# Attention and a low-rank feed-forward on eight cores: P x V behind seven projections, halo tables between weight quarters, feed-forward closes with a lag of three

## What was changed

In the attention units, `av` (P x V) of an odd unit stood between the unit's scores and its filler. Now up to seven filler matmuls (or five of the seven output-projection matmuls in the last units) are issued first, then `av`, then the rest. The cos/sin tables of the halo are loaded behind the first quarter of weight block 1 and not behind all four, with a semaphore of their own; the own-token tables and the edge mask come behind the last quarter, and each own rope waits for them. In the first column block of the feed-forward, tile tt - 3 is closed behind tile tt, where it was tile tt - 1, and VectorE's additions follow in that order.

```diff
+AVMID = 7
+CLOSELAG = 3
@@ tensor_program, loop over units
                 scores(u)
                 lo, hi = FILL_AT[u], FILL_AT[u + 1]
                 if u % 2 == 1 and u >= AVLAG:
+                    mid = min(hi, lo + AVMID)
+                    filler(lo, mid)
+                    if u >= 240:
+                        wo_partial((u - 240) * 7, (u - 240) * 7 + 5)
                     av((u - AVLAG) // 2)
-                filler(lo, hi)
-                if u >= 240:
-                    wo_partial((u - 240) * 7, (u - 240) * 7 + 7)
+                    filler(mid, hi)
+                    if u >= 240:
+                        wo_partial((u - 240) * 7 + 5, (u - 240) * 7 + 7)
+                else:
+                    filler(lo, hi)
+                    if u >= 240:
+                        wo_partial((u - 240) * 7, (u - 240) * 7 + 7)
@@ tensor_program, feed-forward
                     if ob == 0:
                         lm.then_inc(s_lo, 1)
-                        if tt > 0:
-                            ffn_close(0, tt - 1)
+                        if tt >= CLOSELAG:
+                            ffn_close(0, tt - CLOSELAG)
                     else:
                         if ob == 1 and tt == 0:
-                            ffn_close(0, 7)
+                            for t0 in range(8 - CLOSELAG, 8):
+                                ffn_close(0, t0)
                         ffn_close(ob, tt)
@@ vector_program
-            v.wait_ge(s_cst, 48)
+            v.wait_ge(s_cst, 16)
             v.wait_ge(s_cstf, 48)
@@ rope
+                if own:
+                    v.wait_ge(s_csto, 32)
                 v.wait_ge(s_ev, n + 1)
@@ vector_program, feed-forward
             for tt in range(8):
                 lora(tt)
-                if tt >= 1:
-                    ffn_add(tt - 1)
-            for o in range(7, 64):
+                if tt >= CLOSELAG:
+                    ffn_add(tt - CLOSELAG)
+            for o in range(8 - CLOSELAG, 64):
                 ffn_add(o)
@@ gpsimd_program
-            for c in range(4):
+            chunk_load(1, 0, wquad[1])
+            g_.dma_start(out=KV[:, 0:2048], in_=cs_h, max_dma_last_dim=8192).then_inc(s_cst, 16)
+            for c in range(1, 4):
                 chunk_load(1, c, wquad[1])
-            for dst, src in ((KV[:, 0:2048], cs_h), (R[:, COSO:COSO + 2048], cs_o),
-                             (c_edge[:, :], edge_l)):
-                g_.dma_start(out=dst, in_=src, max_dma_last_dim=8192).then_inc(
-                    s_cst, 16)
+            g_.dma_start(out=R[:, COSO:COSO + 2048], in_=cs_o, max_dma_last_dim=8192).then_inc(s_csto, 16)
+            g_.dma_start(out=c_edge[:, :], in_=edge_l, max_dma_last_dim=8192).then_inc(s_csto, 16)
```

More of the change, by code:

```diff
@@ L208, in build_program @@
         s_q0 = [sem(f"quad0_in{c}") for c in range(16)]
-        s_cst, s_cstf = sem("const_cast_in"), sem("const_f32_in")
+        s_cst, s_csto, s_cstf = sem("halo_tables_in"), sem("own_tables_in"), sem("const_f32_in")
         s_w = [[sem(f"w_in{b}_{c}") for c in range(4)] for b in range(2)]
```

## The program it belongs to

```python
q, k = rope(x @ wq), rope(x @ wk);  v = x @ wv
allowed = (j <= i) & (j > i - 1024)
attn = softmax(where(allowed, q @ k.T * 128 ** -0.5, min))
x = layernorm(x + (attn @ v) @ wo)
rank = (8, 16, 32, 64)[argmax(softmax(x @ gate_w.T + gate_b))]
lora = x @ A[:rank].T @ B[:, :rank].T      # its routing weight is 1: only the top one is kept
x = layernorm(x + x @ W.T + b + lora)
```

## The kernel as it stood

| what | value |
|---|---|
| time, median of 3 runs | 2383.47 us (2383.41 to 2412.37) |
| profiled execution, time | 2388.82 us |
| its span on the slowest core (core 7) | 2387.3 us (cores 2353.3 to 2387.3) |
| TensorE (PE) busy | 2097.9 us, 88% |
| VectorE (DVE) busy | 993.3 us, 42% |
| ScalarE (ACT) busy | 587.1 us, 25% |
| PE busy in 500 to 1000 us | 434.52 us of 500, granted clock 0.99 |
| DVE busy in 500 to 1000 us | 347.03 us of 500 |
| ACT busy in 500 to 1000 us | 241.68 us of 500 |
| DMA share in 500 to 1000 us | 0.74 |
| PE busy in 0 to 100, 100 to 200 us | 63.01, 82.01 us |
| PE busy in 1900 to 2000 us | 83.65 us |
| DMA transposes of P, 500 to 1400 us | 213, median 3.7 us from issue to landing |

### Its profile

The page is one execution under the profiler, slowest core; times in us unless marked ns, Lnnn a source line. Parts: engine busy times, 40 slices in busy tenths (PEclk is TensorE's granted clock), DMA queues, the critical chain, the costliest instruction groups (busy, mean ns, idle before and its releaser), DMA issues.

```text
span 2387.3 us, 30994 instructions; the slowest of 8 cores (2353.3 to 2387.3 us)
## 1 busy us (share of the span) xinstructions
PE 2097.9 (88%) x10688; PEld 1016.1 (43%) x10688; DVE 993.3 (42%) x2408; ACT 587.1 (25%) x990; POOL 117.7 (5%) x177
## 2 busy tenths in 40 slices
PE   6499888888888888888888768899999979999998
PEld 2144333444444444444444434344444444444443
DVE  0020005666677666767667664221222422111124
ACT  0130014444444544544444432000000000000003
POOL 3000000000000000000000000000000000000000
PEclk9899989999999999999999989899999989999999
DMA  9973955776777867887767675955554923344426
GB/s 152 170 113 60 152 96 91 111 117 111 127 117 118 126 108 124 123 121 116 124 108 126 110 120 93 155 88 96 100 106 85 190 45 72 72 79 80 80 44 282
DMA packets 407449, 269.28 MB, mean 113 GB/s; under 512 B 358272, under 2 KB 366592, under 8 KB 405248
## 3 DMA queue, kind: packets, MB, share of 16 engines
q0 software_dynamic: 49744, 162.11, 39.9%
q1 hardware_dynamic: 357552, 105.20, 25.2%
HBM read 324.24 MB, written 16.78 MB: 143 GB/s over the span
## 4 chain that ended last, share of the span: by engine, by line
PE 63%; DMA 9%; issue 7%; DVE 7%; ACT 5%; another core or an unknown queue 5%; SPq 1%; DVEq 1%; ACTq 0%; POOL 0%; POOLq 0%
PE PS L403 18%; PE PS L338 16%; PE PS L265 12%; PE PS L248 8%; DMA R<-R 6%; PE PS L320 6%; ACT R L462 5%; DVE PS L529 3%; DVE PS L526 2%; DMA KV<-R 2%; SPq L749 1%; DVE PS L534 1%; DMA R<-wo_r 1%; PE PS L299 1%
## 5 line engine op out<-in xcount | busy, mean ns | idle before, releaser
L265 PE MATMUL PS<-XB,R 128*128 128x512 bf16 x2816 | 654.6, 382 | 3.1 <-ACT R L436 3.1
L403 PE MATMUL PS<-R,KV 128*128 128x512 bf16 x2048 | 462.0, 380 | 1.6 <-DVE XB L592 1.6
L338 PE MATMUL PS<-R,KV 128*128 128x512 bf16 x1840 | 400.0, 381 | 11.9 <-DMA R<-wo_r 11.9
L462 ACT ACTIVATE R<-PS,nmax 128x1152 bf16<-128x1152 f32 x256 | 312.1, 1219 | 389.4 <-DVE rcp L542 382.6
L265 PEld LDWEIGHTS PS<-XB,R 128*128 128x128 bf16 x2816 | 272.7, 99 | 287.7 <-issue 12.3
L248 PE MATMUL PS<-XB,R 128*128 128x512 bf16 x1280 | 288.6, 387 | 73.4 <-DMA R<-wquad 29.4
L403 PEld LDWEIGHTS PS<-R,KV 128*128 128x128 bf16 x2048 | 200.8, 98 | 244.3 <-issue 4.4
L320 PE MATMUL PS<-R,KV 128*128 128x256 bf16 x1152 | 152.1, 279 | 169.7 <-ACT R L462 133.6
L338 PEld LDWEIGHTS PS<-R,KV 128*128 128x128 bf16 x1840 | 180.6, 98 | 231.1 <-issue 15.7
L248 PEld LDWEIGHTS PS<-XB,R 128*128 128x128 bf16 x1280 | 125.8, 99 | 235.7 <-issue 94.0
L534 DVE TENSOR_SCALAR_CACHE_REDUCE PS<-PS,nmid 128x256 f32<-128x256 f32 (+6 forms) x224 | 200.0, 893 | 43.5 <-DVE PS L529 43.5
(11 more groups left out here) (72 smaller groups left out, 1238.4 us busy)
## 6 DMA issues: line engine op xcount, KB each, us to landing
R<-wsl POOLq DMA_DIRECT2D x44, 1024.0 KB, 9.6
R<-wo_r POOLq DMA_DIRECT2D x32, 1024.0 KB, 16.5
R<-w_r POOLq DMA_DIRECT2D x32, 1024.0 KB, 14.2
R<-wquad POOLq DMA_DIRECT2D x16, 1024.0 KB, 40.0
y<-R SPq DMA_DIRECT2D x16, 1024.0 KB, 5.3
XB<-xt POOLq DMA_DIRECT2D x16, 512.0 KB, 35.9
XB<-xt POOLq DMA_DIRECT2D x4, 2048.0 KB, 25.2
XB<-xo POOLq DMA_DIRECT2D x8, 1024.0 KB, 25.8
```

The lines of the kernel that those rows point to most:

```text
L265: mm = t.matmul(bank(6 + n % 2), slot_w(i, kc), XB[:, kc * 1024 + half * 512:kc * 1024 + half * 512 + 512], start=(kc == 0), stop=(kc == D ...
L338: mm = t.matmul(bank(bk), dview[:, kc, tt * 128:(tt + 1) * 128], wblk(ob % 2, kc, 0, 512), start=(kc == k0), stop=(kc == k1 - 1))
L403: mm = t.matmul(bank(m % 6), zst, wblk(ob % 2, kc, 0, 512), start=(kc == 0), stop=False)
L462: a.activation(pbuf(u), PS[:, sbuf0(u):sbuf0(u) + KW], AF.Exp, bias=nmax[:, u % 2:u % 2 + 1], scale=-1.0, accum_out=sums[:, u % 2:u % 2 + ...
```

## Forecast, written ahead of the run

The prediction took a latency loop of 8.1 us per pair of units, over TensorE's some 7.0 us of work, as the limit. Gains of 95 + 5 + 20 + 15 = 135 us gave 2248 us, range 2205 to 2295.

## Measured

The edit saved 6.7% of the run time.

The time fell from 2383.8 us to 2233.8 us (medians of four runs each). The ratio is 0.9332, with a 95% interval of 0.9242 to 0.9423: 6.7% faster. The profiled execution took 2238.14 us; its slowest core is core 2, with a span of 2236.6 us (cores 2198.4 to 2236.6).

A forecast was written before the change was run, and what follows sets the result against it.

The forecast's parts named there:

- The mechanism: Attention units: seven projections ahead of P x V cover its wait for exponentials (mean 1.17 us) by 1.5 us; TensorE becomes the limit.
- largest term: Attention units: a pair of units falls from 8.1 to 7.3 us, about 95 us over 112 pairs with fill.
- The copy of P x V: Attention units: the copy has five projections to hide in, sometimes behind an eviction; one reason for taking 7.3 us a pair.
- strongest way to the other side: Late copy costs each pair its 1.2 us; transposes eat 35 us of start and feed-forward: about 2395 us; slower given 0.02.
- the gain per pair of units: Attention units: latency loop of 8.1 us a pair before, 7.3 us after, put down as about 95 us over 112 pairs.
- The loop before: Attention units, a pair: latency 4.0, P x V 1.0, twelve projections 2.6 and scores 0.5, together 8.1 us.
- The reason given for 7.3 rather than 7.0 us: Attention units: VectorE needs about 3.4 us a unit, nearly TensorE's 3.5, and the copy of P x V sometimes follows an eviction.
- The start: Kernel start: tables behind one weight quarter come some 20 us earlier, cutting TensorE's 25.63 us stand; gains about 20 us.
- The feed-forward: Feed-forward, first closes: two more tiles cover the 16.3 us waited for transposed LoRA rows; gains about 15 us.

## Afterwards

### Why the prediction was right, and the term that was mis-sized

The prediction said 2248 us, in a range of 2205 to 2295 us. The time is 2233.8 us, and the forecast gain of 135 us came out as 150 us. The mechanism was right; the two pair times from which its largest term was worked out were both too low, so that part of the agreement is luck.

**The main cause is that seven projection matmuls now cover the latency from a unit's scores to its exponentials.** Before, TensorE came to P x V with only twelve projections behind the scores of the unit before, and waited for the exponentials, 138.0 us in the mean of the cores. The usual pair of units took 8.35 us, a loop of latency (scores, mask and extreme on VectorE, exponentials on ScalarE, P x V, twelve projections), and now takes 7.14 us, which is TensorE's own work without a gap. The units fell from 1095.4 to 980.4 us in the mean of the cores, 115 of the 151 us by which the stages fell. With this part of the change alone the kernel took 2271.3 us, beside 2392.3 us for the kernel before; with this part alone taken back it took 2355.2 us. That the loop was the limit, and not an engine, is shown by the number of projections put ahead: with three the usual pair took 7.70 us, which is 8.35 less three matmuls of 0.216 us.

**The copy of P x V has its place in five projections behind.** The prediction said that this copy needs matmuls to hide in. With all twelve projections ahead of P x V the next scores waited 0.6 us for the copy in nearly every pair, the pair took 7.93 us and the kernel 2283.6 us, 50 us more than with seven. With seven these waits come to 6.5 us on core 2. The prediction's strongest way to the other side, in which each pair gives back its gain at the copy, thus needs a later P x V than the change has, and even with twelve a pair gives back 0.79 of the 1.21 us.

**The step that was mis-sized is the gain per pair of units.** The prediction took 8.1 us before and 7.3 us after, 0.8 us over 112 pairs. It put that down as 95 us, though the product is 90 us, and as 100 us with the last units. Over the eight cores the mean pair fell from 8.42 to 7.48 us, 0.94 us, which over 112 pairs is 105 us of the 115 us by which the units fell. Both levels were too low, by 0.3 and by 0.2 us, and in the difference the errors largely cancel. The loop before was summed from durations as 8.1 us, while the starts of two successive pairs are 8.35 us apart in the usual case. The trace of the kernel before has the missing 0.25 us: in a usual pair on core 7 a unit's four score matmuls take 0.66 us from the first start to the last end, where the sum had 0.5 us, and P x V starts 0.14 us behind the end of the exponentials, a handoff that the sum left out. Together that is 0.30 us, and 0.05 us come off, as the other three terms were rounded up.

**The reason given for 7.3 rather than 7.0 us was wrong in the main.** The prediction took VectorE to be nearly full, with about 3.4 of 3.5 us a unit, and the copy of P x V to be late at times; the latter does happen, but for 6.5 us in all. TensorE's own work is 7.14 us a pair, and VectorE can go at that pace: with the weight slices cut to 128 of 4096 columns the mean pair was 7.15 us, with VectorE busy 408.8 of 500 us. What keeps the mean above 7.14 us in the changed kernel are transposes of P that come late. The DMA engines carry them beside the slice loads. On core 2 the share of the DMA engines between 500 and 1000 us rose from 0.75 to 0.82, and 25 waits of 49.9 us in all stand ahead of P x V. Two of them, in the timeline of PE, and the slice loads that precede them, in the timeline of POOL, both of the changed kernel on core 2:

```profile
557.34 1.14 PE L322 MATMUL PS<-R,KV 128*128 128x256 bf16 x9 [0.70 <-DMA R<-R]
...
615.65 1.14 PE L322 MATMUL PS<-R,KV 128*128 128x256 bf16 x9 [0.28 <-DMA R<-R]
```

```profile
547.18 0.71 POOL L709 DMA_DIRECT2D R<-wsl  x1 [18.51 <-PE PS L267]
...
606.02 0.70 POOL L709 DMA_DIRECT2D R<-wsl  x1 [18.50 <-PE PS L267]
```

These two waits end 10.2 and 9.6 us behind the issue of a load, and 23 of the 25 end 9.6 to 14.4 us behind one; such a load takes 9.2 us to land in the median. With the slices cut to 128 columns the waits fell from 40.5 to 12.1 us in the mean of the cores, and the units from 980.4 to 944.0 us. So 36 us of the units, in the changed kernel, are the price of the full slice loads. Some 28 us of it are the waits themselves; the rest was not taken apart, and matmuls that ran at the lower clock behind some of the waits are part of it. The Trainium skill says of the engines ("DMA: Bandwidth & Descriptors", "SWDGE vs HWDGE vs iDMA"): what GpSimd issues and what SyncE issues, transposes among it, goes through the same sixteen DMA engines. The trace agrees: on core 2 the transposes issued while a full slice load was under way landed after 8.45 us in the median and the others after 3.28 us, while with the slices cut both groups landed after 3.2 us.

**The start was right.** The prediction expected the halo tables some 20 us earlier behind one weight quarter than behind four. The first rope had waited for a semaphore that the edge mask completed, at 114.66 us, behind four weight quarters. It now begins at 94.54 us, TensorE's stand falls from 25.63 to 2.66 us, and the first scores come 21.5 us earlier, against the 20 us forecast. The head start neither helped nor harmed the units: with the tables and the later closes but without the move of P x V they took 1100.7 us, and in the kernel before 1095.4 us.

**The feed-forward was right.** The prediction expected two more tiles to cover the wait of the first closes. Two more tiles between a LoRA row and its close covered its transpose: the waits fell from 16.3 us (core 7) to 2.6 us (core 2), and the stage by 14.2 us, against the 15 us forecast.

### What to carry to other kernels

Where an engine with little slack waits at the same place in every round, write down the loop of latency that passes through that place, and compare its length with the engine's own work for a round: what stands behind the wait counts on the loop, what stands ahead of it covers it. Move independent work ahead until the two lengths meet, and leave enough behind for what the consumer's own result must still pass; here twelve of twelve lost 50 us against seven. Take the period before from the starts of two successive rounds, since a sum of durations leaves out the handoffs; and expect the faster pace to raise the load on the shared DMA engines (here from 0.75 to 0.82 of their time), on which the remaining waits then hang.

### What the runs showed of the hardware

A DMA transpose of a 128 x 1152 bf16 tile within the on-chip memory of a core landed after 3.2 us in the median with the slices cut. With full slice loads (core 2, 500 to 1200 us) it landed after 8.45 us in the median when it was issued while a load was under way, and after 3.28 us otherwise. The waits it causes are uneven: of the 126 P x V between the units on core 2, 25 waited, 24 of them for 0.3 to 3.6 us and one for 12.8 us.

After some of these waits TensorE ran at the lower of its two clocks (1.2 for 2.4 GHz) for some matmuls. Two rows of the timeline of PE after, core 2:

```profile
431.24 2.08 PE L322 MATMUL PS<-R,KV 128*128 128x256 bf16 x9 [2.34 <-DMA R<-R]
...
520.77 1.14 PE L322 MATMUL PS<-R,KV 128*128 128x256 bf16 x9 [2.76 <-DMA R<-R]
```

The same nine matmuls took 2.08 us behind one wait and 1.14 us behind a longer one; the granted clock was 0.50 from 431.2 to 434.5 us and 1.00 from 520.8 to 524.0 us. So the length of the wait alone does not tell whether the clock falls. Nor does it fall at the same place: behind a wait of 3.62 us, which ended at 494.74 us, the nine matmuls still took 1.14 us, and the granted clock was 1.00 up to 496.0 us and 0.50 from there to 499.4 us; behind one of 2.90 us it was 0.50 already when P x V began, at 797.20 us.
